# Graph layer with residual and norm: output in blocks of 125 consecutive nodes, x added by TensorE

### What is the reference?

```python
x + _L0_gnn_ref(x, weight, src, dst, edge_type)
...
h = feat[src]                       # x: 3125 x 64 f32, 16 relations of 64 x 64
m = m + mask[:, None] * (h @ w_r)   # for each relation r
out = segment_sum(m, dst)
...
return _layernorm(x, axis=-1)       # (v - mean) / sqrt(var + 1e-5)
```

### What was edited?

Block b of the output is now nodes 125 b to 125 b + 124, one node to a partition. x is loaded a second time in this layout once the first copy has been split; its mean is taken by VectorE and subtracted by 25 ScalarE activations. TensorE adds x by a product with the identity into the PSUM bank that the transposes of `outT` then add to. The first 24 blocks (three banks of 8) are added, normalised and stored in the last turn, and the last block after it. The check for the general branch now also asks that the last two groups touch no node under 3000. `y` has a tile of its own.

```diff
-    YCUT = (0, 8, 16, 21, NB)
+    YCUT = (0, 8, 16, 24, NB)
+    EARLY = YT - 1
+    SETTLED = YCUT[EARLY] * NP
...
+            sp.wait_ge(rest_done, 2)
+            for p0, p1 in PARTS:
+                sp.dma_start(x_sb[p0:p1, :, :], x.rearrange("(b p) d -> p b d", p=NP)[p0:p1, :, :]).then_inc(x_again, 16)
             group_loop(sp, turn, first=2)
+            ov = out.rearrange("(b p) d -> p b d", p=NP)
...
+            for n in range(EARLY):
+                sp.wait_ge(y_ready, n + 1)
+                store(n, out_done)
...
+            def center_x():
+                act.wait_ge(x_mean_done, 2)
+                for b in range(NB):
+                    last = act.activation(x_sb[:, b, :], x_sb[:, b, :], ACT.Identity, bias=x_mean[:, b:b + 1])
+                last.then_inc(x_centered, 1)
...
             turn(LAST, False, more=False)
+            act.activation(std[:, 0:1], one[:, :], ACT.Sqrt).then_inc(table_loaded, 1)
+            act.wait_ge(table_loaded, 1)
+            for n in range(EARLY):
+                square(n, (y_done, n + 1), sq_done)
+                if n >= 1:
+                    root(n - 1, (var_done, n), std_done)
+            root(EARLY - 1, (var_done, EARLY), std_done)
             take_agg(LAST, 1)
             take_rel(LAST)
...
-                    add_x()
+                    for n in range(EARLY):
+                        variance(n, sq_done, sqsum_done, var_done)
+                        if n >= 1:
+                            finish(n - 1, std_done, rstd_done, y_ready)
+                    finish(EARLY - 1, std_done, rstd_done, y_ready)
                     add_rel(i)
...
-            def transpose_x(n0, n1):
...
+            def add_x(n):
+                b0, b1 = YCUT[n], YCUT[n + 1]
+                nc.tensor.matmul(y_bank(n), ident[0:NP, 0:NP], x_sb[:, b0:b1, :], start=True, stop=False, skip_group_check=True)
+
+            def add_messages(n, done):
+                b0, b1 = YCUT[n], YCUT[n + 1]
+                for b in range(b0, b1):
+                    last = nc.tensor.matmul(y_bank(n)[:, b - b0, :], outT[:, b * NP:(b + 1) * NP], ident[0:D, 0:D],
+                                            start=False, stop=(b == b1 - 1), skip_group_check=True)
+                last.then_inc(done, 1)
...
                 relate(i - 1)
+                if not more:
+                    pe.wait_ge(x_centered, 1)
+                    for u in range(2):
+                        pe.wait_ge(own_rows[u], (own_turns(LAST, u) + 1) * 4)
+                    for n in range(EARLY):
+                        add_x(n)
                 aggregate(i, 0, odd, window_starts(i, 0))
                 turn_rel(i - 1)
                 if more:
                     fetch_own(i + 1, 0, not odd)
                 else:
-                    transpose_x(0, 3)
+                    pe.wait_ge(rel_added, 4 * LAST)
+                    for n in range(EARLY):
+                        add_messages(n, y_done)
                 aggregate(i, 1, odd, window_starts(i, 1))
                 if not more:
-                    transpose_x(3, XT)
                     relate(i)
                     turn_rel(i)
...
-            yv = outT[:, 0:N].rearrange("d (p b) -> d b p", b=NB)
-            for n in range(YT):
-                for b in range(YCUT[n], YCUT[n + 1]):
-                    last = nc.tensor.transpose(y_bank(n)[:, b - YCUT[n], :], yv[:, b, :], ident[0:D, 0:D])
-                last.then_inc(y_done, 1)
+            pe.wait_ge(y_ready, YT - EARLY)
+            for n in range(EARLY, YT):
+                add_x(n)
+                add_messages(n, y_done)
```

More of the change, by code:

```diff
@@ L102, in gnn_resnorm @@
         reach = sb("reach", [G, GT])
-        far = sb("far", [G, GT])
+        far = sb("far", [G, GT + 2])
+        least = sb("least", [G, 1])
         shift = sb("shift", [G, GT])
@@ L134, in gnn_resnorm @@
         rel_rows = sb("rel_rows", [4 * SPAN, D])
-        y, sq = x_sb, x_rest
+        y, sq = sb("y", [NP, NB, D]), x_rest
         w_mean = sb("w_mean", [2 * D, RQ])
@@ L153, in gnn_resnorm @@
         g_msg = sb("g_msg", [P, D])
-        g_ramp = sb("g_ramp", [P, NB, NP])
+        g_ramp = pick_all[0][:, 0:2 * N].bitcast(f32).rearrange("p (b n) -> p b n", b=NB)
         g_hot = pick_all[1][:, 0:2 * N].bitcast(f32).rearrange("p (b n) -> p b n", b=NB)
@@ L170, in gnn_resnorm @@
         par_set, par_in, any_set = sem("par_set"), sem("par_in"), sem("any_set")
-        xT_done, xT_taken = sem("xT_done"), sem("xT_taken")
+        x_again, x_mean_done, least_set = sem("x_again"), sem("x_mean_done"), sem("least_set")
         gidx_ready, rows_in, late_in = sem2("gidx_ready"), sem2("rows_in"), sem2("late_in")
@@ L183, in gnn_resnorm @@
         y_ready, out_done = sem("y_ready"), sem("out_done")
+        g_y_done, g_sq_done, g_sqsum_done = sem("g_y_done"), sem("g_sq_done"), sem("g_sqsum_done")
+        g_var_done, g_std_done, g_rstd_done = sem("g_var_done"), sem("g_std_done"), sem("g_rstd_done")
+        g_y_ready, g_out_done = sem("g_y_ready"), sem("g_out_done")
         g_prep, g_setT, g_set, g_w_in = sem("g_prep"), sem("g_setT"), sem("g_set"), sem("g_w_in")
@@ L233, in y_bank @@
         def y_bank(n):
-            bank = (own[0], own[1], own[2], rel)[n]
+            bank = own[n % 3]
             k = YCUT[n + 1] - YCUT[n]
@@ L291, in _, with store @@
             sp.dma_start(par_row[:, :], par[:, :]).then_inc(par_in, 16)
+            sp.wait_ge(rest_done, 2)
+            for p0, p1 in PARTS:
+                sp.dma_start(x_sb[p0:p1, :, :], x.rearrange("(b p) d -> p b d", p=NP)[p0:p1, :, :]).then_inc(x_again, 16)
             group_loop(sp, turn, first=2)
+            ov = out.rearrange("(b p) d -> p b d", p=NP)
+            def store(n, done):
+                b0, b1 = YCUT[n], YCUT[n + 1]
+                for p0, p1 in PARTS:
+                    sp.dma_start(ov[p0:p1, b0:b1, :], y[p0:p1, b0:b1, :]).then_inc(done, 16)
+            for n in range(EARLY):
+                sp.wait_ge(y_ready, n + 1)
+                store(n, out_done)
             with go_general(sp):
                 sp.dma_start(g_w[:, :, :], weight.rearrange("r k d -> k r d")).then_inc(g_w_in, 16)
-            for n in range(YT):
-                b0, b1 = YCUT[n], YCUT[n + 1]
+                for n in range(EARLY):
+                    sp.wait_ge(g_y_ready, n + 1)
+                    store(n, g_out_done)
+                sp.wait_ge(g_out_done, 32 * EARLY)
+            for n in range(EARLY, YT):
                 sp.wait_ge(y_ready, n + 1)
-                for p0, p1 in PARTS:
-                    sp.dma_start(out.rearrange("(p b) d -> p b d", b=NB)[p0:p1, b0:b1, :], y[p0:p1, b0:b1, :]).then_inc(out_done, 16)
+                store(n, out_done)
             sp.wait_ge(out_done, 32 * YT)
@@ L317, in _ @@
             pool.memset(outT[:, :], 0.0).then_inc(out_zeroed, 1)
+            pool.memset(least[:, :], float(SETTLED)).then_inc(least_set, 1)
+            pool.wait_ge(least_set, 1)
+            pool.affine_select(out=least[:, :], in_=least[:, :], compare_op=ALU.is_ge, fill=-1.0,
+                               base=-2 * LAST, pattern=[[0, 1]], channel_multiplier=1).then_inc(least_set, 1)
             pool.wait_ge(x_in[0], 32)
@@ L347, in _ @@
             with go_general(pool):
+                pool.wait_ge(own_done[0], (LAST + 1) * 2)
                 pool.iota(g_ramp[:, :, :], pattern=[[1, NB], [NB, NP]], base=0, channel_multiplier=0,
@@ L470, in _, with square, root @@
             clear_agg(1)
+            def center_x():
[3 more added lines that the diff above has]
+                last.then_inc(x_centered, 1)
+            def square(n, ready, done):
+                b0, b1 = YCUT[n], YCUT[n + 1]
+                act.wait_ge(ready[0], ready[1])
+                act.activation(sq[:, b0:b1, :], y_bank(n), ACT.Square).then_inc(done, 1)
+            def root(n, ready, done):
+                b0, b1 = YCUT[n], YCUT[n + 1]
+                act.wait_ge(ready[0], ready[1])
+                act.activation(std[:, b0:b1], var[:, b0:b1], ACT.Sqrt).then_inc(done, 1)
             def turn(i, odd, more=True):
@@ L476, in turn @@
                     take_agg(i - 1, 1)
+                if not more:
+                    center_x()
                 if more and not is_first(i):
@@ L513, in _ @@
                     act.activation(g_rowsT[:, :], rel[0:D, 0:P], ACT.Copy).then_inc(g_T_taken, 1)
[L515 to L526, removed]
+                for n in range(EARLY):
+                    square(n, (g_y_done, n + 1), g_sq_done)
+                    root(n, (g_var_done, n + 1), g_std_done)
+            for n in range(EARLY, YT):
+                square(n, (y_done, n + 1), sq_done)
+                root(n, (var_done, n + 1), std_done)
         @block.vector
@@ L583, in _ @@
             settle()
-            step(v.tensor_scalar(far[:, :], reach[:, :], float(WIN), FAR, ALU.is_ge, ALU.mult))
+            step(v.tensor_scalar(far[:, 0:GT], reach[:, :], float(WIN), FAR, ALU.is_ge, ALU.mult))
```

(52 more changed lines are left out.)

### What did one profiled run look like?

How to read it: one execution, slowest core, us unless ns; L and a number is a source line. 1 busy time by engine, 2 the same in 40 slices (tenths; PEclk the granted TensorE clock), 3 DMA queues, 4 the chain that set the end, 5 groups by cost and what they waited for, 6 DMA issues and landing times.

```text
span 767.1 us, 25286 instructions
## 1 busy us (share of the span) xinstructions
PE 686.2 (89%) x8746; PEld 666.0 (87%) x8747; DVE 655.1 (85%) x2201; ACT 628.5 (82%) x1217; POOL 554.1 (72%) x591
## 2 busy tenths in 40 slices
PE   1769999999999999989998999989989999999945
PEld 1569999999999989989898998989989899999945
DVE  4997898989899898989989889898889979899814
ACT  5678988989898898988888898888988789898713
POOL 2777777777777777777777777777777777777760
PEclk9979999999999999999999999999999999999985
DMA  8423323323322232322222232222223322222111
GB/s 198 99 66 84 77 73 83 79 65 82 79 73 74 79 80 68 79 72 75 79 75 72 79 82 66 79 76 71 80 68 78 81 67 79 82 74 57 51 50 43
DMA packets 29901, 58.93 MB, mean 77 GB/s; under 512 B 11656, under 2 KB 11906, under 8 KB 29882
## 3 DMA queue, kind: packets, MB, share of 16 engines
q0 software_dynamic: 18464, 37.85, 19.4%
q1 hardware_dynamic: 11110, 20.02, 9.9%
q10 hardware_dynamic: 308, 0.80, 0.5%
HBM read 56.23 MB, written 2.40 MB: 76 GB/s over the span
## 4 chain that ended last, share of the span: by engine, by line
PE 53%; POOL 19%; issue 10%; ACT 6%; DMA 5%; DVE 5%; ACTq 0%; POOLq 0%; DVEq 0%
PE own L766 41%; POOL rows L338 19%; PE agg L804 8%; DMA rows<-x_parts,gidx 4%; PE rel L817 3%; ACT pick L429 3%; DVE pick L537 2%; DMA x_sb<-in_x 1%; POOL rows L334 1%; ACT away L423 1%; ACT rows L439 1%; PE own L914 1%; DVE outT L646 0%; DVE onehot L604 0%; ACT gidx L382 0%
## 5 line engine op out<-in xcount | busy, mean ns | idle before, releaser
L338 POOL DMA_INDIRECT rows<-x_parts,gidx x558 | 530.5, 951 | 182.8 <-issue 162.4
L766 PE MATMUL own<-xp,pick 125*128 125x192 bf16 x5725 | 490.4, 247 | 24.1 <-ACT pick L429 11.4
L766 PEld LDWEIGHTS own<-xp,pick 125*128 125x128 bf16 x5725 | 472.9, 98 | 37.5 <-issue 31.8
L537 DVE TENSOR_SCALAR pick<-src_h,node 125x516 bf16<-125x516 f16 (+1 forms) x1220 | 459.4, 456 | 36.3 <-ACT src_h L390 36.3
L423 ACT ACTIVATE away<-src_h,node_neg 125x516 bf16<-125x516 f16 (+1 forms) x305 | 192.5, 693 | 8.5 <-PE own L766 6.9
L429 ACT ACTIVATE pick<-away,one 125x516 bf16<-125x516 bf16 (+1 forms) x305 | 192.1, 697 | 0.0
L804 PE MATMUL agg<-onehot,rows 128*128 128x112 bf16 x2418 | 136.1, 215 | 38.2 <-DMA rows<-x_parts,gidx 28.8
L804 PEld LDWEIGHTS agg<-onehot,rows 128*128 128x128 bf16 x2418 | 126.1, 100 | 44.0 <-issue 41.9
L604 DVE TENSOR_SCALAR onehot<-ramp,krel 128x112 bf16<-128x112 bf16 x806 | 148.9, 261 | 0.0
L438 ACT ACTIVATE rows<-own 128x384 bf16<-128x384 f32 x122 | 57.4, 470 | 78.2 <-PE own L766 77.8
L402 ACT ACTIVATE aggT<-agg 64x512 f32<-64x512 f32 x124 | 72.9, 588 | 20.9 <-PE agg L804 19.3
(11 more groups left out here) (67 smaller groups left out, 85.9 us busy)
## 6 DMA issues: line engine op xcount, KB each, us to landing
src_b<-in_src SPq DMA_DIRECT2D x61, 258.0 KB
rows<-x_parts,gidx POOLq DMA_INDIRECT x577, 2.5
x_parts<-xp SPq DMA_DIRECT2D x1, 728.0 KB
x_parts<-xp SPq DMA_DIRECT2D x1, 672.0 KB
out<-x_sb SPq DMA_DIRECT2D x2, 224.0 KB
x_sb<-in_x ACTq DMA_DIRECT2D x1, 364.0 KB
x_sb<-in_x ACTq DMA_DIRECT2D x1, 336.0 KB
src_i<-in_src SPq DMA_DIRECT2D x1, 312.0 KB
```

The costliest lines, as they stand in the source:

```text
L338: pool.indirect_dma_start(rows[:, u, j, :], None, x_parts, bass.IndirectOffsetOnAxis(ap=gidx[:, u, j:j + 1], axis=0)).then_inc(rows_in[u] ...
L537: v.tensor_scalar(pick[u][:, b, 0:CUT * cut_width(u, odd)], src_h[u][:, :, 0:cut_width(u, odd)], node[:, b:b + 1], None, ALU.is_equal).the ...
L766: return nc.tensor.matmul(own_slot(u, h), pick[u][:, b, h * P:(h + 1) * P], xp[:, b, 0:SPLIT, :].rearrange("p s d -> p (s d)"), start=(b = ...
```

### What were the times without the change?

| what | us |
|---|---|
| time, median of 3 runs (lowest, highest) | 769.41 (768.37, 769.57) |
| the profiled execution's own time | 768.98 |
| its span | 767.1 |
| TensorE matmul busy | 686.2 (89%) |
| VectorE busy | 655.1 (85%) |
| ScalarE busy | 628.5 (82%) |
| GpSimd busy | 554.1 (72%) |

### Did it help?

New time over old: 0.9965, so close to no change.

| what | before | after |
|---|---|---|
| median of 15 runs, us (lowest, highest) | 769.14 (767.3, 771.19) | 767.26 (762.19, 767.91) |
| ratio, 95% interval | | 0.9965 (0.9951 to 0.9979) |
| span of the profiled execution, us | 767.1 | 763.7 |
| its time, us | 768.98 | 765.74 |

By the ratio, the change made the kernel faster by 0.35%, 2.7 us of 769.14 (the two medians are 1.9 us apart); the forecast was 8.2 us, and the time lies outside its range. The profiled execution after is 1.5 us under its kernel's median, so its span shows 3.4 us.

The account below looks back on a forecast made before the run. The last turn was taken as bound by waits along the last gathers. Savings of 1.2 + 7.3 = 8.5 us, less about 0.3 us for stores meeting gathers: 769.4 - 8.2 gives 761.2 us, range 759.2 to 764.2.

Parts of the forecast that it names:

- The tail of 12.3 us: After the last message add: 25 transposes, four normalisation rounds and stores, 12.3 us, would become one block's work and store, 5.0 us.
- The relation products: Behind the last aggregation: without 13 transposes of x holding TensorE until 750.87, these products could start about 1.2 us sooner.
- The three products of x and the 24 message adds: Last turn: this added TensorE work should fit under the gathers; the adds priced at most 6 us, by 5.16 for 21.
- 7.8 us of idle time: TensorE's idle time, 5.90 and 1.88 us, in front of the last aggregation, expected to hold the added work.
- The 25 activations of ScalarE: Earlier in the last turn: 25 small ScalarE activations, counted among the added work that should fit under the gathers.
- The stores and the second load of x: Stores of 24 blocks from about 744 on should fit under the gathers; the second load is early, far from its use.
- the 0.3 us that the forecast set down for this: Last turn: about 0.3 us of the saving comes back from stores meeting the last gathers.
- the strongest way to a slower kernel: Early turns: the 800 KB second load, some 18 us, holds up sources and gathers by 10 us; about 771 us; slower 0.03.

### Why was the prediction right in direction and wrong in size?

The forecast was 8.2 us off 769.4; measured by the ratio it was 2.7 us. The main cause of the outcome: the tail behind the last message add became 4.9 us shorter (12.25 to 7.32 us in the two traces), but the last aggregation ended 2.8 us later (748.16 to 751.00), because TensorE's new work in the last turn, 24 message products of 8.62 us above all, did not fit under the gathers; and 2.5 us of what was left of the tail is a wait around an instruction fetch that the longer, untaken branch brought on.

- **The tail of 12.3 us would become 5.0: right, but for a term that was left out.** It took 7.32 us, of which 2.51 us passed with TensorE idle after everything it needed was there. With the 27 products that were added to TensorE's part of the untaken branch left out, it started 0.05 us behind VectorE's add, and the tail was 4.88 us (753.78 to 758.66); that kernel took 761.51 us, ratio 0.9921 against 0.9965. Each product is two matmuls and two weight loads in the trace, so the jump became some 108 instructions longer. The Trainium skill, in "Runtime: NRT & Kernel Launch", section "Instruction fetch mechanics", says that a taken branch whose target is not in the two pages that are loaded makes the engine wait for a transfer. The trace agrees: two 16 KB instruction packets in the tail where the kernel with the short branch has one. With the early stores left out the idle time was still 3.0 us, so traffic of the stores is not behind it. The last 1.5 us of the wait, after the transfer's end, show no activity, and what fills them stays open.

- **The relation products would start 1.2 us sooner once the 13 transposes of x are gone: right.** They start 1.34 us behind the last aggregation where it was 2.50. Their own length, though, goes with the clock: with the branch short, x centred by VectorE and transposes for the message products, the clock had fallen to 0.50 ahead of a wait of 2.15 us for gathers, and the 16 products took 3.65 us, against 2.10 at 0.88 before and 1.97 at 0.96 after the change.

- **The three products of x and the 24 message adds would take at most 6 us and fit into 7.8 us of idle time, so that the last aggregation would end no later: the step that failed.** The 24 message adds alone took 8.62 us. Their price came from the old transposes, 5.16 us for 21, each of them one matmul with one weight load; an f32 product of the same tile is two of each. The clock differed too. The old transposes ran at 0.50 of it, as this window of the kernel before shows (us, busy time and count of TensorE, its weight loads, VectorE, ScalarE and GpSimd, then granted clock, DMA share, GB/s):

```profile
754.90:761.00 6.10, 6.07 (x25) 5.88 (x25) 2.26 (x6) 1.98 (x6) 0.00 (x0) 0.50 0.00 0
```

Of the 48 matmuls of the new products, 18 ran at 0.99, 0.11 us each, and 30 at 0.50, 0.22 us each. All 48 at 0.11 us would be some 5.3 us, an estimate, so at full clock the price would have held by luck, one error against the other; the doubled count and the half clock together carried it over 6 us. What made the clock fall is not shown. The idle time was counted as one pool of 7.8 us, too: the adds cannot start before VectorE's add of the turn before (738.62), and no part of the last aggregation went ahead of them. The three products of x were in the sum without a price of their own; they took 2.81 us, ahead of the turn's first aggregation and outside this idle time. With transposes in place of the message products (x left out of these blocks) the 24 took 3.22 us, the aggregation ended 23.6 us behind the start of the last one-hot products in place of 27.9, and the kernel took 760.71 us, ratio 0.9901.

- **The 25 activations of ScalarE were held to be off the path: wrong.** They took 6.08 us, and in ScalarE's order the copies that free the PSUM banks stood behind them, so TensorE's products of x began 3.25 us behind the start of the relation products. With one VectorE instruction in their place it was 1.76 us, the last aggregation ended 26.1 us behind the start of the last one-hot products in place of 27.9, and the kernel took 763.82 us, ratio 0.9942.

- **The stores and the second load of x would cost about nothing: right.** Without the early stores the ratio was 0.9977, no better. In the kernel with the branch short, x centred by VectorE and transposes, the early stores run beside the last gather; it took 2.75 us there and 2.54 before, near the 0.3 us that the forecast set down for this. The last one-hot products began at 723.09, 0.2 us later than before, so in this execution the second load held up the turns by no more than that, and the strongest way to a slower kernel, 10 us lost to that load, did not come about.

With the fetch, the activations and the doubled products undone together (branch short, x centred by VectorE, transposes in place of the products), the kernel took 761.72 us, ratio 0.9910; the forecast of 761.2 from 769.4 is a ratio of 0.9893. That is 0.0055 of the 0.0072 between the changed kernel (0.9965) and the forecast, and 1.7 us more, 0.0022, went into the slower relation products of that kernel. The transposes alone, with the other two costs left in, came out no worse (0.9901), so the three do not add up: each moves TensorE against the gathers and the clock.

Left open is the spread: the changed kernel's 15 runs lie between 762.19 and 767.91 us, where the kernel with transposes has 760.3 to 761.1 in four. The traces show two things that differ between executions, the start of the last turn (720.98 to 723.09) and the length of the 48 matmuls (7.23 to 8.62 us), which goes with the clock: it fell 3.4 us into the shortest and 1.9 us into the longest. No run isolates either.

### What carries over to other kernels?

Price new work by a row of the same operation, type and granted clock, not of a like one: an f32 product is two matmuls where an f32 transpose is one, each of these took about 0.11 us at full clock and 0.22 at half, and the idle time it is to fit into must lie between its own inputs and its reader. Ask of a branch that is not taken how long the jump over it becomes, and keep that jump away from the critical end, or let it pass while the engine waits for something else (neither was tried here). A wait for data that opens in front of TensorE costs twice when the clock falls in it: in the kernel before it fell to 0.50 within the wait of 5.90 us, and the 18 aggregation matmuls behind that took 1.86 us, where 39 took 2.08 us at full clock.

### What was not expected of the hardware?

- Code that never ran cost time: 27 products more in an untaken branch, 1.7 to 2.5 us between VectorE's last add and TensorE's next matmul; TensorE's idle time there was 3.0 to 3.8 us in the four kernels that had them, and 1.3 us, the wait for VectorE, in the two that had not.
- TensorE's clock fell to 0.50 two microseconds into 64-column f32 products and stayed there while its row shows it busy for 6.70 of 6.70 us. The 39 matmuls of the aggregation that followed took 3.77 us at 0.53, where 39 of the same shape at full clock took 2.08.
